# An SSD scan worked in groups of eight heads instead of four, with two copies moved to ScalarE

**Trace summary.** The page is one execution under the profiler, slowest core; times in us unless marked ns, Lnnn a source line. Parts: engine busy times, 40 slices in busy tenths (PEclk is TensorE's granted clock), DMA queues, the critical chain, the costliest instruction groups (busy, mean ns, idle before and its releaser), DMA issues.

```text
span 8393.2 us, 48826 instructions; the slowest of 8 cores (8369.8 to 8393.2 us)
## 1 busy us (share of the span) xinstructions
PE 2603.5 (31%) x11608; PEld 1247.9 (15%) x11752; DVE 3300.1 (39%) x6914; ACT 1207.0 (14%) x1907; POOL 137.5 (2%) x254
## 2 busy tenths in 40 slices
PE   0333333333333332003242234224323422432343
PEld 0111111111111110001121112012111201111121
DVE  1433333333333441265533443453444344334433
ACT  0111111111111111001111111111111111111111
POOL 0000000000000000000000000000000000000000
PEclk9555555555555555555665565566556656655665
DMA  3001100000010002410100110010011001001100
GB/s 79 24 24 32 28 25 24 24 24 24 24 29 29 24 24 51 91 49 17 35 22 17 35 30 27 16 36 25 15 33 30 27 16 36 26 16 31 34 23 16
DMA packets 364997, 250.58 MB, mean 30 GB/s; under 512 B 320096, under 2 KB 322401, under 8 KB 356530
## 3 DMA queue, kind: packets, MB, share of 16 engines
q0 software_dynamic: 30768, 132.96, 5.2%
q1 hardware_dynamic: 297216, 74.76, 4.6%
q10 hardware_dynamic: 36738, 39.72, 1.4%
HBM read 117.33 MB, written 68.19 MB: 22 GB/s over the span
## 4 chain that ended last, share of the span: by engine, by line
DVE 38%; PE 27%; DMA 13%; issue 10%; ACT 9%; DVEq 2%; ACTq 1%; POOLq 0%; POOL 0%; SPq 0%
PE ps L238 27%; DVE qv L425 6%; DVE convX L433 3%; DVE hT L726 2%; ACT mtq L660 2%; DMA u<-u 2%; ACT gq L648 2%; DVEq L75 2%; DVE convX L391 2%; DMA sflat<-s_scr 2%; ACT convX L482 1%; ACT Xtm L1217 1%; DVE bwq L664 1%; DVE mtq L698 1%; DVE mtq L690 1%
## 5 line engine op out<-in xcount | busy, mean ns | idle before, releaser
L238 PE MATMUL ps<-convBC 64*128 64x128 bf16 x64 | 16.8, 262 | 2795.9 <-DVE um L358 1413.3
L238 PE MATMUL ps<-xnT,warena 128*128 128x256 bf16 (+2 forms) x4480 | 586.9, 292 | 421.4 <-DMA xdT<-xd 274.6
L238 PE MATMUL ps<-mtq,Xtm 128*128 128x128 bf16 x1024 | 287.4, 281 | 1270.7 <-DVE mtq L698 1270.7
L726 DVE CAST hT<-ps 64x512 bf16<-64x512 f32 x256 | 174.7, 683 | 1047.2 <-PE ps L238 1047.2
L238 PEld LDWEIGHTS ps<-xnT,warena 128*128 128x128 bf16 (+2 forms) x4480 | 437.8, 105 | 573.4 <-issue 489.4
L664 DVE TENSOR_TENSOR bwq<-Btm,mtq 128x256 bf16<-128x256 bf16 x256 | 108.8, 425 | 1022.5 <-ACT mtq L660 1022.5
L425 DVE TENSOR_TENSOR qv<-stgX,cwX 128x1012 bf16<-128x1012 bf16 x384 | 465.5, 1212 | 45.3 <-DVE convBC L411 7.5
L238 PE MATMUL ps<-sflat,ones 3*64 3x512 bf16 (+1 forms) x512 | 301.0, 588 | 428.3 <-ACT gq L648 244.1
L238 PEld LDWEIGHTS ps<-convBC 64*128 64x128 bf16 x64 | 6.4, 100 | 2812.4 <-issue 2812.4
L721 ACT CAST convX<-ps 128x512 bf16<-128x512 f32 x256 | 150.3, 587 | 1737.9 <-PE ps L238 1737.9
L238 PE MATMUL ps<-warena,Xtm 128*128 128x512 bf16 x992 | 285.8, 455 | 236.6 <-DVE Xtm L1266 138.2
(11 more groups left out here) (153 smaller groups left out, 4113.9 us busy)
## 6 DMA issues: line engine op xcount, KB each, us to landing
u<-u POOLq DMA_DIRECT2D x64, 512.0 KB, 4.2
sp_x<-stgX POOLq DMA_DIRECT2D x16, 1024.0 KB, 4.2
sp_y<-convX POOLq DMA_DIRECT2D x16, 1024.0 KB, 4.1
stgX<-sp_x POOLq DMA_DIRECT2D x16, 1024.0 KB, 5.4
ybw<-sp_y POOLq DMA_DIRECT2D x16, 1024.0 KB, 5.1
ur<-u POOLq DMA_DIRECT2D x32, 512.0 KB, 3.9
out<-ostg ACTq DMA_DIRECT2D x64, 256.0 KB, 2.0
wstage<-ipw POOLq DMA_DIRECT2D x16, 512.0 KB, 5.4
```

Of the source, the lines that this page charges most:

```text
L238: lambda e: e.matmul(out_ap, lhsT, rhs, start=start, stop=stop),
L726: lambda e, h0=h0: e.tensor_copy(hTb[:, h0 * 128:(h0 + 4) * 128], ps[0:64, PB_S:PB_S + 512]),
```

**Starting point.**

| quantity | value |
|---|---|
| median of 3 runs | 8399.52 us (8395.97 to 8400.42) |
| the profiled execution's own time | 8394.73 us |
| its span, slowest core | 8393.2 us (all cores 8369.8 to 8393.2) |
| TensorE busy | 2603.5 us, 31% |
| TensorE weight loads | 1247.9 us, 15% |
| VectorE busy | 3300.1 us, 39% |
| ScalarE busy | 1207.0 us, 14% |
| mean granted TensorE clock | 0.571 to 0.573 of full speed |
| chain that ended last | VectorE 38%, TensorE 27%, DMA 13%, issue 10%, ScalarE 9% |

**Task.**

```python
def _ssd_scan(x, dt, A, B, C):
    def step(h, inp):
        x_t, dt_t, B_t, C_t = inp
        dA = jnp.exp(dt_t * A)
        h = h * dA[:, :, None, None] + jnp.einsum('bh,bhp,bn->bhpn', dt_t, x_t, B_t)
        y = jnp.einsum('bhpn,bn->bhp', h, C_t)
        return (h, y)
    ...
def _branch(zxbcdt, conv_w, conv_b, dt_bias, A_log, D, norm_w):
    ...        # z, xBC, dt; causal conv and silu over xBC; x has 16 heads of 128
    y = _ssd_scan(x, dt, A, Bm, Cm) + D[None, None, :, None] * x
    yz = y * _silu(z)
    return yz * rsqrt(mean(yz * yz, -1) + EPS) * norm_w
...
xn = _layernorm(x)                       # x is (8, 4096, 1024)
zxbcdt = xn @ in_proj_w.T
s = (branch_fw(zxbcdt) + reversed(branch_bw(reversed(zxbcdt)))) @ out_proj_w.T
g = _silu(quantized(xn) @ quantized(weight).T + bias)
out = x + s * g
```

**Patch.** The loop over head groups runs twice over eight heads in place of four times over four. The buffers mtq, gq, gcq, bwq and diagq double. The y matmuls now write the PSUM banks that held the decay matrix. The state matmuls use one bank, so they run in two halves of four heads with a ScalarE copy after each. That copy of the state and the copy of cbt move from VectorE to ScalarE.

```diff
@@ -171,11 +171,11 @@
         A("b3c", [48, G], BF16)
         A("sflat", [35, 16, 128], BF16)
         A("cbt", [128, 128], BF16)
-        A("mtq", [128, 512], BF16)
-        A("gq", [64, 512], BF16)
-        A("gcq", [64, 512], BF16)
-        A("bwq", [128, 256], BF16)
-        A("diagq", [64, 256], BF16)
+        A("mtq", [128, 1024], BF16)
+        A("gq", [64, 1024], BF16)
+        A("gcq", [64, 1024], BF16)
+        A("bwq", [128, 512], BF16)
+        A("diagq", [64, 512], BF16)
         A("hT0", [64, NH * 128], BF16)
         A("ybw", [128, NH, G], BF16)
         A("siluz", [128, NH, G], BF16)
@@ -625,36 +625,44 @@
             anchor = (Q - 1) if dirn == "fw" else 0
             csl = slice(c * Q, (c + 1) * Q)
             v = sb
-            mm(ps[:, PB_X:PB_X + 128], v["convBC"][0:64, 0, csl],
+            mm(ps[:, 3072:3072 + 128], v["convBC"][0:64, 0, csl],
                v["convBC"][0:64, 1, csl], True, True,
                wait=["ts", ("tv", tvm), "qd", "qy"])
-            p.op("vector",
-                 lambda e: e.tensor_copy(v["cbt"][:], ps[:, PB_X:PB_X + 128]),
-                 wait=["tp"], inc="tv")
-            cbv = p.mark("tv")
-            for hq in range(4):
-                h0 = hq * 4
-                pd = PB_D[q_rot[0] % 2]
+            p.op("scalar",
+                 lambda e: e.copy(v["cbt"][:], ps[:, 3072:3072 + 128]),
+                 wait=["tp"], inc="ts")
+            cbv = p.mark("ts")
+            for hq in range(2):
+                h0 = hq * 8
+                pd = 1024 + 1024 * (q_rot[0] % 2)
                 q_rot[0] += 1
-                dsl = slice(pd, pd + 512)
+                py = 1024 + 1024 * (q_rot[0] % 2)
+                dsl = slice(pd, pd + 1024)
                 cb0 = 32 * c
-                pd2 = PB_D[(q_rot[0]) % 2]
-                gsl = slice(pd2, pd2 + 512)
+                gsl = slice(py, py + 512)
+                g2sl = slice(py + 512, py + 1024)
                 mm(ps[0:64, gsl], v["ones3"][cb0:cb0 + 3, 0:64],
                    v["sflat"][cb0:cb0 + 3, h0:h0 + 4, :], True, True,
                    wait=["qd", "ts", ("tv", tvm)])
+                mm(ps[0:64, g2sl], v["ones3"][cb0:cb0 + 3, 0:64],
+                   v["sflat"][cb0:cb0 + 3, h0 + 4:h0 + 8, :], True, True)
                 t1v = p.mark("tp")
                 p.op("scalar",
-                     lambda e: e.activation(v["gq"][:], ps[0:64, gsl], AF.Exp),
+                     lambda e: e.activation(v["gq"][:],
+                                            ps[0:64, py:py + 1024], AF.Exp),
                      wait=[("tp", t1v), "ts", ("tv", tvm)], inc="ts")
                 gv = p.mark("ts")
-                mm(ps[:, dsl], v["ones3"][cb0:cb0 + 3, :],
-                   v["sflat"][cb0:cb0 + 3, h0:h0 + 4, :], True, False,
-                   wait=[("ts", gv)])
-                mm(ps[:, dsl], v["b3c"][:, csl],
-                   v["ind3"][:, h0:h0 + 4, :], False, False)
-                mm(ps[:, dsl], v["i128"][:],
-                   v["maskst"][:], False, True)
+                for nn in range(2):
+                    nsl = slice(pd + nn * 512, pd + nn * 512 + 512)
+                    mm(ps[:, nsl], v["ones3"][cb0:cb0 + 3, :],
+                       v["sflat"][cb0:cb0 + 3, h0 + nn * 4:h0 + nn * 4 + 4, :],
+                       True, False,
+                       wait=[("ts", gv)] if nn == 0 else ())
+                    mm(ps[:, nsl], v["b3c"][:, csl],
+                       v["ind3"][:, h0 + nn * 4:h0 + nn * 4 + 4, :],
+                       False, False)
+                    mm(ps[:, nsl], v["i128"][:],
+                       v["maskst"][:], False, True)
                 t2v = p.mark("tp")
                 p.op("scalar",
                      lambda e: e.activation(v["mtq"][:], ps[:, dsl], AF.Exp),
@@ -662,71 +670,82 @@
                 mtv = p.mark("ts")
                 p.op("vector",
                      lambda e: e.tensor_tensor(
-                         v["bwq"][:].rearrange("p (h n) -> p h n", h=4),
-                         v["Btm"][:, c, :].unsqueeze(1).broadcast_to([128, 4, 64]),
-                         v["mtq"][:].rearrange("p (h t) -> p h t", h=4)[
+                         v["bwq"][:].rearrange("p (h n) -> p h n", h=8),
+                         v["Btm"][:, c, :].unsqueeze(1).broadcast_to(
+                             [128, 8, 64]),
+                         v["mtq"][:].rearrange("p (h t) -> p h t", h=8)[
                              :, :, anchor:anchor + 1].broadcast_to(
-                                 [128, 4, 64]),
+                                 [128, 8, 64]),
                          op=ALU.mult),
-                     wait=[("ts", mtv), ("tv", cbv)], inc="tv")
+                     wait=[("ts", mtv), ("ts", cbv), "tv"], inc="tv")
                 p.op("vector",
                      lambda e: e.tensor_tensor(
-                         v["diagq"][:].rearrange("p (h n) -> p h n", h=4),
-                         v["i64"][:].unsqueeze(1).broadcast_to(
-                             [64, 4, 64]),
-                         v["gq"][:].rearrange("p (h t) -> p h t", h=4)[
+                         v["diagq"][:].rearrange("p (h n) -> p h n", h=8),
+                         v["i64"][:].unsqueeze(1).broadcast_to([64, 8, 64]),
+                         v["gq"][:].rearrange("p (h t) -> p h t", h=8)[
                              :, :, anchor:anchor + 1].broadcast_to(
-                                 [64, 4, 64]),
+                                 [64, 8, 64]),
                          op=ALU.mult),
                      wait=["tv"], inc="tv")
                 p.op("vector",
                      lambda e: e.tensor_tensor(
-                         v["gcq"][:].rearrange("p (h t) -> p h t", h=4),
-                         v["gq"][:].rearrange("p (h t) -> p h t", h=4),
-                         v["convBC"][0:64, 1, csl].unsqueeze(1).broadcast_to([64, 4, 128]),
+                         v["gcq"][:].rearrange("p (h t) -> p h t", h=8),
+                         v["gq"][:].rearrange("p (h t) -> p h t", h=8),
+                         v["convBC"][0:64, 1, csl].unsqueeze(1).broadcast_to(
+                             [64, 8, 128]),
                          op=ALU.mult),
-                     wait=[("ts", gv), "tv"], inc="tv")
+                     wait=["tv"], inc="tv")
                 p.op("vector",
                      lambda e: e.tensor_tensor(
-                         v["mtq"][:].rearrange("p (h t) -> p h t", h=4),
-                         v["mtq"][:].rearrange("p (h t) -> p h t", h=4),
+                         v["mtq"][:].rearrange("p (h t) -> p h t", h=8),
+                         v["mtq"][:].rearrange("p (h t) -> p h t", h=8),
                          v["cbt"][:].unsqueeze(1).broadcast_to(
-                             [128, 4, 128]),
+                             [128, 8, 128]),
                          op=ALU.mult),
                      wait=["tv"], inc="tv")
                 p.op("vector",
                      lambda e: e.tensor_tensor(
                          v["mtq"][:], v["mtq"][:],
-                         v["ddiag"][:, h0 * 128:(h0 + 4) * 128], op=ALU.add),
+                         v["ddiag"][:, h0 * 128:(h0 + 8) * 128], op=ALU.add),
                      wait=["tv"], inc="tv")
                 opv = p.mark("tv")
-                py = PB_Y[q_rot[1] % 2]
-                q_rot[1] += 1
-                for hh in range(4):
-                    h = h0 + hh
-                    ysl = slice(py + hh * 128, py + (hh + 1) * 128)
-                    xop = v["Xtm"][:, h * CPG + c, :]
-                    mm(ps[:, ysl], xop,
-                       v["mtq"][:, hh * 128:(hh + 1) * 128], True, False,
-                       wait=[("tv", opv), "ts"] if hh == 0 else ())
-                    mm(ps[:, ysl], hTa[:, h * 128:(h + 1) * 128],
-                       v["gcq"][:, hh * 128:(hh + 1) * 128], False, True)
-                    ssl = slice(PB_S + hh * 128, PB_S + (hh + 1) * 128)
-                    mm(ps[0:64, ssl], v["bwq"][:, hh * 64:(hh + 1) * 64],
-                       xop, True, False)
-                    mm(ps[0:64, ssl], v["diagq"][:, hh * 64:(hh + 1) * 64],
-                       hTa[:, h * 128:(h + 1) * 128], False, True)
+                for half4 in range(2):
+                    sev = p.mark("ts")
+                    for hh4 in range(4):
+                        hh = half4 * 4 + hh4
+                        h = h0 + hh
+                        ysl = slice(pd + hh * 128, pd + (hh + 1) * 128)
+                        xop = v["Xtm"][:, h * CPG + c, :]
+                        w0 = ()
+                        if hh == 0:
+                            w0 = [("tv", opv), "ts"]
+                        elif hh4 == 0:
+                            w0 = [("ts", sev)]
+                        mm(ps[:, ysl], xop,
+                           v["mtq"][:, hh * 128:(hh + 1) * 128], True, False,
+                           wait=w0)
```

(27 more changed lines are left out.)

**Predicted.** The prediction took the scan's serial chain across TensorE, ScalarE and VectorE as the bound: 212 us saved, 38 more hidden, 22 lost, so 8399.5 - 228, or 8170 us, range 8110 to 8245.

**After the run.** Change in run time: -2.8%.

The changed kernel takes 8164.13 us (median of 8 runs, 8158.58 to 8169.97), the kernel before 8399.65 us in the same comparison (8 runs, 8395.29 to 8406.86). The ratio is 0.972, with a 95% interval of 0.9709 to 0.9731: 235.5 us less. The mean granted clock of the profiled execution is 0.569 to 0.574 on the eight cores, against 0.571 to 0.573 before, and inside a scan group it is 0.50 (the 1.2 GHz level) in both kernels (2426 to 2438 us before, 2378 to 2399 us after), so the clock has no visible part in it. The profiled execution took 8164.77 us.

What follows compares the result with a forecast made beforehand.

Steps and rivals of the forecast that it cites:

- The chain is serial: Inner scan of both passes: 256 groups of 11.55 us, one engine working at a time, 2957 us with nothing beside it.
- From the g matmul to the mtq exponential: First stage of a group: 3.35 us plus 2.12 for four more matmuls and 0.43 for a wider exponential, 5.90 us.
- From there to the y matmuls: Second stage of a group: 3.55 us becomes 3.55 + 0.43 + 5 x 0.27, put at 5.31 us.
- The linear prices: Wider operations: ScalarE's exponential at 0.84 ns a column; VectorE 0.42 us for 512 columns, 0.69 for 1012.
- The slower side: Five VectorE operations with a broadcast operand lose their rate at 1024 columns: 0.5 us more each, 330 us, giving 8500; chance 0.04.
- The last stage: From y matmuls to next group: two halves of 4.65 us less 0.09 each, y copy queued behind second state copy, 9.12 + 1.1.
- One group 21.4 us and 212 us saved: Eight-head group in the scan: 21.4 us against 23.1 for two four-head groups, 1.7 us saved 128 times.
- the longer front of the first group is hidden: 15 groups of the second pass: the exponential waits for VectorE anyway, so 15 x 2.55 = 38 us more is saved.
- cbt's copy costs 22 us on ScalarE: Chunk head: the copy stands between first matmul and g matmul, about 0.46 us in 49 chunks, 22 us lost.

**Why the prediction was right.**

It forecast 8170 us, and 8164 was measured. The main cause of the 235.5 us is the one it gave: the scan is one serial chain with one engine at work at a time, and a group of eight heads pays the fixed cost of most instructions and hand-offs once where two groups of four paid twice. With VectorE's five operations per group split into ten of the old widths, and all else at eight heads, the kernel took 8304.9 us against 8387.9 for the kernel before: 152 us of the gain are gone. The saving in the stretches of TensorE and ScalarE is read from the timelines; no run isolates it.

A group runs in three stages: from the g matmul, its first, to the mtq exponential, which ScalarE takes of the decay matrix; from there to the y matmuls, with VectorE's five operations between; and from the y matmuls over the copies of y and of the state to the next g matmul. The first two gave 2.61 us a group, 334 us in 128 groups; the third took 0.83 us of it back, 106 us. The prediction's steps, one by one:

- The chain is serial, so a group's saving shows in full: right. By the timelines of one piece each, a piece of pass A spent 93.26 us in the scan before and 87.22 after, 6.04 less, which is 4 groups at 1.78 less 2 heads of a chunk at 0.54 (cbt's copy, below). The mean of the 16 pieces and eight cores is 6.25.
- From the g matmul to the mtq exponential 5.90 us: 5.82 measured. From there to the y matmuls 5.31: 5.37 (its own terms, 3.55 + 0.43 + 5 x 0.27, make 5.33). The linear prices held: 1024 columns on ScalarE took 1017 to 1024 ns (forecast 1.02 us), VectorE's operations 683 to 692 ns (forecast 0.69). The slower side, that a broadcast operand costs VectorE its rate at 1024 columns (1.2 us each), did not come.
- The last stage 9.12 + 1.1 = 10.2 us: 10.13. The size was right, the reasons in part; for the 1.1 it gave no working. It took 0.09 us off each of the two halves because ScalarE copies the state faster than VectorE. For the first half that came: the second half's matmuls wait for that copy, and 4.65 us became 4.56. For the end of the group it did not, because at four heads it was not the state copy that ended the group but the y copy beside it, 0.59 us on ScalarE: with the state copy moved to ScalarE in the kernel before, the next g matmul still came 0.83 us after y's copy began, and the group grew by 0.49 us, 125 us in all. The trace had named the state copy as what released the g matmul, but releasers are inferred: in the program that matmul waits for ScalarE's count, and the two copies ended 0.1 us apart. Behind the second half the y copy started 0.48 us late and ran 0.42 us longer. On the whole the eight-head kernel gained in spite of the move: with both state copies back on VectorE it is 54 us faster still.
- One group 21.4 us and 212 us saved: 21.32 and 1.78 x 128 = 228, because the three stages together were put 0.1 us too high.
- In 15 pieces of pass B the longer front of the first group is hidden behind the quantization on VectorE, 38 us: right, and a little more is hidden. As a mean of all cores such a piece saves 9.60 us and one of pass A 6.25, so 3.35 x 15 = 50 us. The longer front is 5.82 - 3.35 = 2.47 us of it; what is left, 0.9 us, is of the size of two things: the longer head of the first chunk (0.54) is hidden too, which the prediction allowed for by counting cbt's loss in 49 of 64 chunks, and cbt's copy (0.3) has left VectorE's queue, which it did not count. ScalarE's timeline of such a piece, the kernel before and then the changed one, from the first mtq exponential to the last y copy:

```profile
5074.27 0.60 ACT L660 ACTIVATE mtq<-ps 128x512 bf16<-128x512 f32 x1 [19.89 <-DVE cbt L632]
...
5106.37 0.59 ACT L648 ACTIVATE gq<-ps 64x512 bf16<-64x512 f32 x1 [1.05 <-PE ps L238]
...
5118.65 0.59 ACT L648 ACTIVATE gq<-ps 64x512 bf16<-64x512 f32 x1 [1.78 <-PE ps L238]
...
5163.21 0.59 ACT L721 CAST convX<-ps 128x512 bf16<-128x512 f32 x1 [6.77 <-PE ps L238]
```

```profile
4952.40 1.02 ACT L668 ACTIVATE mtq<-ps 128x1024 bf16<-128x1024 f32 x1 [17.99 <-DVE xd L993]
...
5032.38 1.00 ACT L744 CAST convX<-ps 128x1024 bf16<-128x1024 f32 x1
```

The first fence ends at 5163.21 + 0.59, 89.53 us after it begins; the second at 5032.38 + 1.00, 80.98 us after. That is 8.55 us less, and cbt's copy, 0.3 us, no longer stands between the quantization and the exponential: 8.85 in this piece, 9.60 in the mean of all such pieces.
- cbt's copy costs 22 us on ScalarE: 0.54 us at the head of a chunk by the traces (22.59 - 21.32 = 1.27 after, 12.28 - 11.55 = 0.73 before, the 12.28 between the exponentials at 5106.37 and 5118.65), in 49 chunks 26 us. With the copy back on VectorE the kernel took 18 us less and its scan 22 us less; the 18 are within the uncertainty of the two comparisons.

That 8170 came within 6 us of 8164 is in part luck. Its terms sum to 228 us; over all pieces the scan took 3261 us before and 3010 after, 251 us less as a mean of the cores (16 pieces at 6.25, 15 at 9.60, the last at 6.61). Not all of it reached the metric: in this pair of executions everything outside the scan, which the change does not touch, took 15 us more, and the slowest core lay 12 us above the mean of the cores, where it had been 7. That rest ran from 5109 to 5141 us in the eight traces of this case, without following the edits; why is not shown.

What the change left on the table is in its third stage. One PSUM bank for both halves of the state makes TensorE's second half wait for the first copy; with a second bank the halves are 3.70 us apart in place of 4.56, and the kernel takes 133 us less (110 us of it by the timeline), about half of what the whole change brought.

**What to carry to other kernels.**

In a serial chain over several engines, price each stage as a fixed part plus columns, from two rows of different width, and multiply the fixed part by the number of instructions that the wider group removes. Then look at what the wider group shares: a buffer that is used twice inside the group keeps a wait that the wider group could have saved, and two copies that queue on one engine give part of the gain back. And before a copy is moved to another engine, see which of the copies that run side by side ends the wait; here it was the one that was not moved.

**What the runs showed of the hardware.**

A VectorE operation on 256 columns at full cost per column and one on 512 columns at half of it take the same, 425 ns (bwq and mtq before); doubled they take 692 and 691 ns. So 256 more columns of bwq cost 267 ns, as much as 512 more of mtq, and if the cost is linear 158 ns are fixed in both. With the 0.10 us between one operation's end and the next one's start, five operations more are 5 x 0.26 = 1.3 us, which is what the split measured in each group (1.30). The Trainium skill, page "VectorE: DVE Perf Modes", section "The TRN2 errata", says that SBUF latency is exposed between instructions, so that a single large tile pays it once and many small ones each time; for an fp32 add it gives (N + 151)/0.96 ns. This case's bf16 operations agree: by that formula N = 256 and 512 are 424 and 691 ns, and mtq's 512 and 1024 columns take as long as N of half that.

On ScalarE, 512 columns more cost 425 ns in the exponential (598 to 1024) and 417 in the copy out of PSUM (587 to 1004). Two copies queued on ScalarE start 0.48 us apart though the first is shown with 0.58 us, so the second overlaps its end by 0.10 us; five VectorE operations in a row leave 0.10 us between one's end and the next one's start.
